# First of two mixture-of-experts layers: results stored in tile order and gathered per token, in place of scattered rows

## The chip, the cores and the metric

The kernel runs on one core of one Trainium2 chip. The metric is device microseconds of one execution. The kernel before takes 722.3 us (median of three runs, 721.96 to 725.43). All times of the trace come from one profiled execution.

## The reference, cut to what matters

The input is 8 batches of 512 tokens with 256 features, float32. Four layers follow one another, each with a residual: a scan layer (stage A below), an expert layer, a linear attention (stage B), and the same expert layer again with the same weights.

```python
x = x + scan_layer(layernorm(x))
x = x + ffn(layernorm(x), Wg, bg, We, be)
x = x + linear_attention(layernorm(x))
x = x + ffn(layernorm(x), Wg, bg, We, be)

def ffn(x, Wg, bg, We, be):                  # 8 experts, 256 -> 256, the best 2 of each token
    gate = softmax(x @ Wg + bg)
    vals, idx = top_k(gate, 2)
    gate_sparse = spread(vals, idx) / sum(vals)
    y = einsum('bsi,eoi->bseo', x, We) + be
    return einsum('bseo,bse->bso', y, gate_sparse)
```

## The kernel before, in words

**Tokens and tiles.** X holds all 32 tiles of 128 tokens in SBUF. An expert layer is done in two halves of 4 batches, so there are four passes, numbered n = 0 and 1 (first layer) and n = 2 and 3 (second layer). Each pass works on 40 tiles of 128 rows that all belong to one expert, in 5 rounds of 8 tiles, and a round in 4 pairs of tiles (`AT_ONCE` 8, `PAIRS` 4, `ROUNDS` 5).

**Routing.** While stage A (or B) still runs, the tokens of each finished batch are normalised (`route_normalise`), the logits and the two best experts are found (`route_choice`), each choice gets a row number in its expert's part of the DRAM tensor `slots` (`route_slots`), and POOL scatters the normalised rows there with indirect DMAs, 8 of 128 rows for a batch (`scatter_tile`, L979). A row is 260 numbers: 256 features and four beside them, that is the second gate, the difference of the gates, the first choice's expert, and the place where the result belongs. `count_slots` and `tile_table` (DVE) make from the counts a table of which 128 rows form each tile (`RP`, read by SP) and which expert it has (`EP`, read by PE). Routing of the last batch of a half reaches into pass 0 (or 2): `last_routing` puts its parts behind chosen pairs.

**A pass.** SP loads each tile's rows (`round_rows`, L320 to L340: one table value read for a pair, then two DMAs). PE transposes a pair (`slot_transposes`, L495), ACT copies it rounded (`slot_high`, L804), DVE makes the rest (`slot_low`, L1420), and PE multiplies by the chosen expert's weights (`slot_products`, L508 to L511). Transposes run two pairs ahead of products. DVE works out a gate and a destination for every row (`slot_gates`, L1408 to L1413), ACT scales the result out of PSUM (`slot_outputs`, L814), and POOL sends each tile with one indirect DMA to the DRAM tensor `chosen`, two places per token (`send`, L1028): 80 sends in a layer. `slot_gates` and `slot_outputs` wait for the send of the same slot in the round before (`e_sent`). Wherever PE, ACT, DVE, POOL and SP wait, they wait in the written order of their own queue.

**Coming back.** In pass 1 ACT loads `chosen` of the first half by token (`load_back`, L844) and DVE adds it to X (`add_back`, L1427). The second half is added in stage B by two accumulating DMAs for a batch from POOL (`add_first`, `add_second`, L1037 and L1045). Pass 3 adds the first half in the same way as pass 1, and the last four batches are added at the end.

**Other work in pass 0 and 1.** DVE makes the arguments of stage B's sine and cosine tables (`trig_argument`), ACT copies stage B's weights between the passes (L876) and takes the sines before the last round of pass 1 (`trig_tables`, L851), and PE turns the tables in that round (`trig_transposes`, L539). Then stage B begins with the transposes at L388.

**Stage B.** `b_body` exists for every engine. POOL's (L1095 to L1113) scatters the batch before last, takes two inverse roots on which DVE waits (L963, L1093), issues the two accumulating DMAs, and takes the root for batch b + 3.

```python
def round_rows(i, n, pads=False):            # SP, L320
    for j in range(PAIRS):
        two = sp.value_load(RP[...])
        ...                                  # waits for this pair's transposes and DVE's copy, one round back
        for v in range(2):
            sp.dma_start(XR[:, 2 * j + v, :], slots[n % 2][rows of the tile, :])
```

Of the kernel before, what the change touches and what calls it, by code (L numbers as in the profile page):

```python
# [21 lines left out]
ALU = mybir.AluOpType  # L22
ACT = mybir.ActivationFunctionType
AX = mybir.AxisListType
# [14 lines left out]
NE = 8  # L39
# [6 lines left out]
ROW = 260  # L46
R_W2, R_DW, R_E1, R_TO = D, D + 1, D + 2, D + 3
# [48 lines left out]
def build(nc, x, consts, params, win, wout, wqkvu, wo, we, biases, slots, chosen, bias_both, out):  # L96
    with ExitStack() as ctx:
# [53 lines left out]

        BACK = part(10, T, 2 * D)
# [15 lines left out]
        bias_raw, bias_hl = sb("bias_raw", [P, BIAS_W]), [sb(f"bias_hl{i}", [P, BIAS_W], F32R) for i in range(2)]  # L168
        XT = sb("XT", [P, KD, L])
        LGX, M8, MIX = sb("LGX", [P, T, LPAD]), sb("M8", [P, T, 8]), sb("MIX", [P, T, 8], U32)  # L170
        EI, GAP = sb("EI", [P, T, 2]), sb("GAP", [P, T])
        MASK, BOTH = sb("MASK", [P, T, 2, NE], BF16), sb("BOTH", [P, T, NE], BF16)
        POS, PICK, SLOT = sb("POS", [P, T, NE]), sb("PICK", [P, T, 2, NE]), sb("SLOT", [P, T, 2])
# [9 lines left out]
        CMP = [free.rearrange("p (t e) -> p t e", e=NE) for free in (work[:, 11264:11264 + TILES * NE], decay[:, 0:TILES * NE])]  # L183
        ET, SKIP, RT = sb("ET", [P, TILES]), sb("SKIP", [P, TILES]), sb("RT", [P, TILES])
        RP_f, EP_f = sb("RP_f", [1, TILES // 2]), sb("EP_f", [1, ROUNDS])

        EC, RP, EP = sb("EC", [P, 2 * TILES]), sb("RP", [1, TILES], I32), sb("EP", [1, 2 * ROUNDS], I32)
# [43 lines left out]

        back_in, back_one, back_done = sem("back_in"), sem("back_one"), sem("back_done")
        added1, added2 = ([sem(f"added{k}_{i}") for i in range(2)] for k in (1, 2))
# [51 lines left out]
        def _(sp):  # L285
# [22 lines left out]
            pairs_read = sp.alloc_register("pairs_read")  # L308
# [11 lines left out]
            def round_rows(i, n, pads=False):  # L320

                g = n * ROUNDS + i
                if pads:
                    sp.wait_ge(pad_idx, n + 2)
                for j in range(PAIRS):
                    two = sp.value_load(RP[0:1, bass.ds((n % 2) * (TILES // 2) + i * PAIRS + j, 1)], min_val=0, max_val=(1 << 18) - 1)
                    used = n or after_first(i)
                    if used:
                        sp.reg_mov(pairs_read, (g - 1) * PAIRS + j + 1)
                    for v in range(2):  # L330
                        first = sp.snap(nc.s_assert_within(((two >> 9) if v else two) & 511, 0, NE * ROOM + NE - 1,
# [7 lines left out]
                    if pads:  # L339
                        pad_slots(n + 1, j)  # L340
# [1323 lines left out]
```

## Time and profile before

| | |
|---|---|
| runs | 725.43, 721.96, 722.3 us; median 722.3 |
| profiled execution | 725.35 us, its span 723.4 us |
| busy in the span | PE 590.4, DVE 493.7, POOL 391.9, ACT 253.8 us |
| stage A | 0 to about 180 us |
| first expert layer | about 180 to 320 us |
| stage B | about 320 to 580 us |
| second expert layer | about 580 to 724 us |

Times in the rows are counted from the start of the span. In a row of a group of instructions, "busy, mean ns of one | idle before, releaser" gives the engine's idle time just before these instructions and what ended it; "issue" is time in which the engine waited for nothing that the profile shows. In a row of the timeline the bracket says the same for one instruction.

### The profile page before, as it was taken

What the parts mean: (1) busy time and instruction counts of PE and PEld (TensorE: products, weight loads), DVE (VectorE), ACT (ScalarE), POOL (GpSimd) and SP (SyncE); (2) the same over time, 40 slices, a digit from 0 to 9 for tenths busy, and PEclk for the clock granted to TensorE, in tenths of its full rate; (3) what the DMA queues carried; (4) which work ended last, traced back from release to release, by engine and by line L of the source; (5) the groups of instructions that cost most, each with busy time, mean ns of one, the idle gap of its engine ahead of it and who ended that gap; (6) DMA issues with size and microseconds to landing.
All of it is one profiled execution on the core that took longest, in us unless ns stands there. A gap on an engine that the chain in (4) does not pass through costs nothing.

```text
span 723.4 us, 14401 instructions
## 1 busy us (share of the span) xinstructions
PE 590.4 (82%) x3728; PEld 528.1 (73%) x3729; DVE 493.7 (68%) x1707; ACT 253.8 (35%) x536; POOL 391.9 (54%) x399
## 2 busy tenths in 40 slices
PE   2799888897978687779999999999988799668840
PEld 2678777786878587667888897878877599668730
DVE  4899889888658475855767767668566677345635
ACT  2544324431335263443413414132230155235420
POOL 3123677757577777860222645516234577777760
PEclk9899999998869889989999999989998699979975
DMA  9430221133656568630214324101211366668959
GB/s 320 140 101 16 74 75 60 67 119 111 179 154 193 169 158 292 195 105 1 34 26 66 81 59 82 52 16 59 67 53 46 111 188 196 189 174 264 305 178 347
DMA packets 65271, 92.60 MB, mean 128 GB/s; under 512 B 9894, under 2 KB 49713, under 8 KB 65206
## 3 DMA queue, kind: packets, MB, share of 16 engines
q1 hardware_dynamic: 41688, 41.68, 19.9%
q0 software_dynamic: 18592, 40.18, 17.5%
q10 hardware_dynamic: 4928, 9.97, 4.5%
q8 instruction: 31, 0.51, 0.3%
q14 instruction: 32, 0.26, 0.1%
HBM read 47.35 MB, written 48.62 MB: 133 GB/s over the span
## 4 chain that ended last, share of the span: by engine, by line
PE 40%; DVE 16%; issue 14%; POOL 11%; DMA 8%; SPq 3%; ACT 2%; POOLq 0%; DVEq 0%; ACTq 0%
POOL slots L979 6%; PE ps L648 5%; PE ps L430 4%; PE ps L265 3%; PE ps L267 3%; PE ps L266 3%; DMA chosen<-work,DEST 3%; PE ps L409 3%; PE ps L495 3%; PE ps L508 3%; DMA work<-slots 2%; PE ps L509 2%; PE ps L510 2%; POOL chosen L1028 2%; DVE work L1165 2%
## 5 line engine op out<-in xcount | busy, mean ns | idle before, releaser
L979 POOL DMA_INDIRECT slots<-XNR,IDX x128 | 141.1, 1102 | 115.4 <-DVE IDX L1254 81.7
L1028 POOL DMA_INDIRECT chosen<-work,DEST x160 | 169.6, 1060 | 52.8 <-issue 38.6
L814 ACT ACTIVATE work<-ps,GW 128x256 f32<-128x256 f32 x160 | 67.2, 472 | 113.8 <-PE ps L511 60.8
L495 PE MATMUL ps<-con,work 128*128 128x128 f32 x320 | 55.3, 302 | 38.6 <-DMA work<-slots 20.5
L495 PEld LDWEIGHTS ps<-con,work 128*128 128x128 f32 x320 | 39.9, 155 | 45.1 <-issue 29.0
L409 PE MATMUL ps<-wout_s,work 128*128 128x256 f32 x256 | 64.6, 402 | 0.0
L508 PE MATMUL ps<-we_h,win_h 128*128 x160 | 51.4, 321 | 8.0 <-DVE win_l L1420 8.0
L409 PEld LDWEIGHTS ps<-wout_s,work 128*128 128x128 f32 x256 | 49.8, 204 | 6.8
L508 PE MATMUL ps<-we_h,XH 128*128 x160 | 51.0, 319 | 2.7 <-DVE XL L1420 2.7
L1408 DVE TENSOR_TENSOR IND<-BESIDE,EC 128x2 f32<-128x2 f32 x80 | 12.8, 160 | 59.0 <-DMA chosen<-work,DEST 56.9
L886 ACT ACTIVATE work<-ps 128x256 f32<-128x256 f32 x32 | 12.3, 384 | 110.6 <-PE ps L616 58.8
L509 PE MATMUL ps<-we_l,win_h 128*128 x160 | 48.2, 301 | 0.0
L510 PE MATMUL ps<-we_h,win_l 128*128 x160 | 48.2, 301 | 0.0
L511 PE MATMUL ps<-be_rows,ones 128*128 x160 | 47.0, 294 | 0.0
L509 PE MATMUL ps<-we_l,XH 128*128 x160 | 46.9, 293 | 0.0
L510 PE MATMUL ps<-we_h,XL 128*128 x160 | 46.5, 291 | 0.0
L648 PE MATMUL ps<-wo_s,work 128*128 128x256 f32 x128 | 43.7, 481 | 0.8 <-DVE work L1544 0.8
L741 ACT ACTIVATE work<-ps,par 128x512 f32<-128x512 f32 x32 | 22.0, 688 | 55.5 <-PE ps L267 54.4
L1420 DVE TENSOR_TENSOR win_l<-ps,win_h 128x512 fp32r<-128x512 f32 x40 | 27.5, 687 | 20.3 <-ACT win_h L804 20.3
L430 PEld LDWEIGHTS ps<-par,XT 128*128 128x128 f32 x256 | 33.4, 210 | 10.1 <-ACT XT L728 9.9
L430 PE MATMUL ps<-par,XT 128*128 128x8 f32 x256 | 33.8, 268 | 8.0 <-ACT XT L728 8.0
L508 PEld LDWEIGHTS ps<-we_h,win_h 128*128 128x128 f32 x160 | 33.3, 208 | 9.1 <-issue 8.4
(181 smaller groups left out, 1628.4 us busy)
## 6 DMA issues: line engine op xcount, KB each, us to landing
work<-slots SPq DMA_DIRECT2D x160, 130.0 KB
work<-chosen ACTq DMA_DIRECT2D x8, 1024.0 KB
slots<-PAD SPq DMA_DIRECT2D x32, 130.0 KB
X<-chosen POOLq DMA_DIRECT2D x8, 512.0 KB, 5.9
out<-X SPq DMA_DIRECT2D x8, 512.0 KB
work<-chosen SPq DMA_DIRECT2D x4, 1024.0 KB, 8.9
X<-x SPq DMA_DIRECT2D x1, 3072.0 KB, 18.8
chosen<-work,DEST POOLq DMA_INDIRECT x160
```

What stands on the lines that cost most here:

```text
L409: pe.matmul(acc, y[:, m, t * P:(t + 1) * P], wout_s[:, m, :], start=(m == 0), stop=False)
L430: last = pe.matmul(GB[2][:, t * NE:(t + 1) * NE], XT[:, k, t * P:(t + 1) * P], wg_s[:, k * NE:(k + 1) * NE], start=(k == 0), stop=(k == KD ...
L495: last = pe.transpose(ET4[j][:, at:at + P], XR[:, 2 * j + v, c * P:(c + 1) * P], ident)
L508: pe.matmul(out_, high, we_h[:, k, bass.ds(first, D)], start=(k == 0), stop=False)
L509: pe.matmul(out_, high, we_l[:, k, bass.ds(first, D)], start=False, stop=False)
L510: pe.matmul(out_, low, we_h[:, k, bass.ds(first, D)], start=False, stop=False)
L511: last = pe.matmul(out_, ones2[:, :], be_rows[:, bass.ds(first, D)], start=False, stop=True)
L648: pe.matmul(acc, ZT[:, c, t * P:(t + 1) * P], wo_s[:, c, :], start=(c == 0), stop=False)
L814: act.mul(YO[:, s, :], GB[j % 2][:, v * D:(v + 1) * D], GW[:, s:s + 1]).then_inc(e_y, 1)
L979: pool.indirect_dma_start(out=slots[half], out_offset=bass.IndirectOffsetOnAxis(ap=IDX[parity][:, j:j + 1], axis=0), in_=XNR[parity][:, t, ...
L1028: pool.indirect_dma_start(out=chosen[half], out_offset=bass.IndirectOffsetOnAxis(ap=DEST[:, s:s + 1], axis=0), in_=YO[:, s, :], in_offset= ...
L1420: dve.tensor_tensor(EXL[j], ET4[j], EXH[j].bitcast(F32), ALU.subtract).then_inc(e_lo, 1)
```

## The change

In the first expert layer the results are no longer scaled and scattered. ACT copies a pair's results out of PSUM unscaled (`slot_results`), and after every second pair stores four tiles with one plain DMA from its own queue into the DRAM tensor `results`, in the order of the tiles (`store_quad`). DVE works out for each token and choice the row in `results` (`gather_index`, 14 instructions for a half) and keeps the two gates of each token (`GATE`). POOL fetches the rows of a batch with 4 indirect DMAs for a choice (`fetch`), and DVE multiplies by the gate and adds to X in one instruction per tile (`add_choice`, 4 for a choice). Batches 0 to 2 are fetched and added during pass 1, batch 3 at the start of stage B, batches 4 to 7 in POOL's and DVE's `b_body`, where the accumulating DMAs were. `load_back` and `add_back` remain in pass 3 alone, `slot_gates` in passes 2 and 3.

In all four passes SP reads one table value and loads four tiles for it, waiting for both pairs of a group of four before the first; `tile_table` gets three more instructions and two more steps. POOL's queue holds the scatters of batches 6 and 7 at the head of pass 0, not between the sends. DVE's and POOL's loops around these parts are written out.

```diff
@@ sync
+                for q in range(2):
+                    four = sp.value_load(RP[0:1, bass.ds((n % 2) * (TILES // 4) + i * 2 + q, 1)])
                     if used:
-                        sp.reg_mov(pairs_read, (g - 1) * PAIRS + j + 1)
+                        sp.reg_mov(quads_read, (g - 1) * PAIRS + 2 * q + 2)
+                        sp.wait_ge(tab_done, n + 1)
+                        sp.wait_ge(e_t, quads_read)
+                        sp.wait_ge(tab_done, n + 1)
+                        sp.wait_ge(e_beside, quads_read)
+                    for v in range(QUAD):
...
                     if pads:
-                        pad_slots(n + 1, j)
+                        pad_slots(n + 1, 2 * q)
+                        pad_slots(n + 1, 2 * q + 1)
@@ scalar
+            def slot_results(g, j):
+                act.wait_ge(e_mm, g * PAIRS + j + 1)
+                if after_first(g):
+                    act.wait_ge(y_stored[j // 2], g * 16)
+                act.activation(YO[:, 2 * j:2 * j + 2, :], bank2(GB[j % 2]), ACT.Copy).then_inc(e_y, 2)
+            def store_quad(i, n, q):
+                act.wait_ge(e_y, ((n * ROUNDS + i) * PAIRS + 2 * q + 2) * 2)
+                act.dma_start(by_quad[n % 2][bass.ds(i * 2 + q, 1)].squeeze(0),
+                              YO[:, QUAD * q:QUAD * (q + 1), :].rearrange("p v d -> p (v d)")).then_inc(y_stored[q], 16)
...
-                    slot_outputs(g, j)
-                    if n % 2 and more and j == PAIRS - 1:
-                        load_back(i, n)
+                    if n < 2:
+                        slot_results(g, j)
+                        if j % 2:
+                            store_quad(i, n, j // 2)
+                    else:
+                        slot_outputs(g, j)
+                    if n == 3 and more and j == PAIRS - 1:
+                        load_back(i)
@@ gpsimd
+            def fetch(b, c):
+                if c == 0 or b >= 3:
+                    for q in range(2):
+                        pool.wait_ge(y_stored[q], 16 * ROUNDS * (b // HALF + 1))
+                    pool.wait_ge(gidx_done, b // HALF + 1)
+                for t in range(T):
+                    at = 2 * (b * T + t) + c
+                    pool.indirect_dma_start(out=FETCHED[b][c][:, t, :], out_offset=None, in_=results[b // HALF],
+                                            in_offset=bass.IndirectOffsetOnAxis(ap=GIDX[:, at:at + 1], axis=0)
+                                            ).then_inc(fetched[c][b % 2], 16)
...
-            first_half(0)
-            second_half(0)
+            route_inv_std(B - 1, 0)
+            scatter(B - 2, 0, 0)
+            scatter(B - 1, 0, 1)
+            fetch(0, 0)
+            fetch(0, 1)
+            for parity in range(2):
+                pool.wait_ge(r_scattered[parity], 16 * 2 * T * (B // 2))
+            fetch(1, 0)
+            fetch(1, 1)
+            pool.wait_ge(added, 1)
+            fetch(2, 0)
+            fetch(2, 1)
+            inv_std(0, LN_B)
...
                 if has4:
-                    add_first(b + 4)
-                if has4:
-                    add_second(b + 4)
+                    if b:
+                        pool.wait_ge(added, b + 2 + 1)
+                    fetch(b + 4, 0)
+                    pool.wait_ge(added_one, b + 4)
+                    fetch(b + 4, 1)
                 if has3:
                     inv_std(b + 3, LN_B)
 
             inv_std(1, LN_B)
+            pool.wait_ge(e_mm, 2 * ROUNDS * PAIRS)
+            fetch(3, 0)
+            fetch(3, 1)
             inv_std(2, LN_B)
-            all_sent(1)
@@ vector
+                if f == 0:
+                    dve.wait_ge(bias_out, 32)
+                    dve.tensor_scalar(GATE[:, bass.ds(b * T, T), 0], XNR[parity][:, :, R_DW], 0.5, 0.5, ALU.mult, ALU.add)
+                    dve.tensor_scalar(GATE[:, bass.ds(b * T, T), 1], XNR[parity][:, :, R_DW], -0.5, 0.5, ALU.mult, ALU.add).then_inc(r_gate, 1)
...
+            def add_choice(b, c):
+                dve.wait_ge(fetched[c][b % 2], 16 * T * (b // 2 + 1))
+                if c:
+                    dve.wait_ge(added_one, b + 1)
+                elif b in (0, HALF):
+                    dve.wait_ge(r_gate, b + HALF)
+                for t in range(T):
+                    here = X[:, b * T + t, :]
+                    last = dve.scalar_tensor_tensor(out=here, in0=FETCHED[b][c][:, t, :], scalar=GATE[:, b * T + t, c:c + 1],
+                                                    in1=here, op0=ALU.mult, op1=ALU.add)
+                last.then_inc(added if c else added_one, 1)
...
@@ vector, last_routing (pass 0) and preparations (pass 1)
+                elif f == 0 and after == 9:
+                    gather_index(0)
...
+                if f == 0 and after == 15:
+                    gather_index(1)
...
-                elif after == 13:
-                    moments(0, LN_B, back_done, 1)
+                elif after in (8, 9):
+                    add_choice(0, after - 8)
+                elif after in (13, 14):
+                    add_choice(1, after - 13)
+                elif after == 16:
+                    moments(0, LN_B, added, 1)
+                elif after in (18, 19):
+                    add_choice(2, after - 18)
@@ vector, b_body
                 masked_sums(b)
                 if has1:
                     k_parts(b + 1, 0)
+                    if has3:
+                        add_choice(b + 3, 0)
...
                 if has3:
-                    if isinstance(b, int) and b + 3 < HALF:
-                        moments(b + 3, LN_B, back_done, b + 4)
-                    else:
-                        moments(b + 3, LN_B, added2[1 - parity], (((b + 3) >> 1) - 1) * 16)
+                    add_choice(b + 3, 1)
+                    moments(b + 3, LN_B, added, b + 4)
```

## Rows read from the trace of the kernel before

**Rows 1.** Busy time by stretch: us, then busy us (instructions) of each engine, PEclk, DMA share, GB/s.
```profile
180.00:256.00 76.00, 59.02 (x408) 56.30 (x408) 46.24 (x201) 30.01 (x68) 54.54 (x53) 0.81 0.59 175
256.00:320.00 64.00, 50.19 (x368) 47.43 (x368) 43.84 (x154) 31.84 (x69) 49.02 (x46) 0.91 0.66 204
...
436.00:467.00 31.00, 29.74 (x185) 26.13 (x184) 22.09 (x76) 8.80 (x21) 15.56 (x17) 0.94 0.32 70
```
**Rows 2.** Groups of POOL's instructions, 180 to 322 us.
```profile
L1028 POOL DMA_INDIRECT chosen<-work,DEST x80 | 87.2, 1089 | 26.0 <-issue 20.3 <-ACT work L814 5.7
L979 POOL DMA_INDIRECT slots<-XNR,IDX x16 | 15.5, 970 | 4.8 <-issue 4.2 <-ACT work L814 0.6
```
**Rows 3.** Who waited for whom, 180 to 320 us: total us, times, longest.
```profile
DVE IND L1408 <- DMA chosen<-work,DEST: 32.4, 13, 8.1
```
**Rows 4.** Timeline of PE in the first expert layer: start, us, line, operation.
```profile
183.93 0.56 PE L508 MATMUL ps<-we_h,XH 128*128 x1
...
186.41 0.60 PE L495 MATMUL ps<-con,work 128*128 128x128 f32 x4
...
188.50 0.60 PE L495 MATMUL ps<-con,work 128*128 128x128 f32 x4
...
204.03 0.58 PE L508 MATMUL ps<-we_h,win_h 128*128 x1 [5.68 <-DVE win_l L1420]
...
302.70 0.63 PE L495 MATMUL ps<-con,work 128*128 128x128 f32 x4 [0.37 <-issue]
...
320.07 1.07 PE L388 MATMUL ps<-con,XN 128*128 128x128 f32 x8 [2.06 <-issue]
```
**Rows 5.** The chain of waits in order of time, 175 to 210 us: start, us, what.
```profile
176.19 0.38 SPq L338
176.92 0.36 SPq L338
...
178.78 2.51 DMA work<-slots
...
207.38 3.21 PE ps L430 x16
```
**Rows 6.** Timeline of DVE, 150 to 275 us.
```profile
170.19 0.17 DVE L1287 TENSOR_TENSOR_SCAN CI<-ones_e,NT 128x8 f32<-128x8 f32 x1
170.40 0.49 DVE L1288 TENSOR_TENSOR work<-con,CI 128x320 f32<-128x320 f32 x1
...
203.02 0.68 DVE L1420 TENSOR_TENSOR win_l<-ps,win_h 128x512 fp32r<-128x512 f32 x1
```
**Rows 7.** Timeline of ACT between and at the end of passes 0 and 1.
```profile
254.71 1.06 ACT L876 ACTIVATE wq_h<-cosN 128x1024 fp32r<-128x1024 f32 x1
...
304.50 0.84 ACT L814 ACTIVATE work<-ps,GW 128x256 f32<-128x256 f32 x2 [2.78 <-issue]
...
306.29 1.15 ACT L851 ACTIVATE sinT<-work 128x512 f32<-128x512 f32 x2 [0.95 <-DVE X L1427]
```
**Rows 8.** DMA queues, 182 to 322 us: packets, MB, share of 16 engines.
```profile
q1 hardware_dynamic: 11945, 11.05, 30.1%
q0 software_dynamic: 4560, 10.53, 20.6%
```
**Rows 9.** Timeline of POOL in one period of stage B.
```profile
440.21 1.46 POOL L1037 DMA_DIRECT2D X<-chosen  x1
...
449.14 1.04 POOL L956 TENSOR_TENSOR rstd<-veps,minus_half 128x4 f32<-128x4 f32 x1
457.59 1.13 POOL L979 DMA_INDIRECT slots<-XNR,IDX  x1 [7.41 <-DVE IDX L1254]
```
**Rows 10.** Timeline of DVE in the same period.
```profile
434.09 0.76 DVE L1522 BATCH_NORM_STATS2 ostats<-ps 128x6 f32<-128x256 f32 x2 [1.02 <-PE ps L629]
...
447.25 1.29 DVE L1160 TENSOR_TENSOR XL<-ps,XH 128x512 fp32r<-128x512 f32 x2 [1.06 <-ACT XH L717]
```
**Rows 11.** The page's costliest groups: POOL's sends of both expert layers.
```profile
L1028 POOL DMA_INDIRECT chosen<-work,DEST x160 | 169.6, 1060 | 52.8 <-issue 38.6
```

More of the change, by code:

```diff
@@ L46 @@
 ROW = 260
+QUAD = 4
 R_W2, R_DW, R_E1, R_TO = D, D + 1, D + 2, D + 3
@@ L93, in shape_constants, with build @@
     return c
-def build(nc, x, consts, params, win, wout, wqkvu, wo, we, biases, slots, chosen, bias_both, out):
+def build(nc, x, consts, params, win, wout, wqkvu, wo, we, biases, slots, results, chosen, bias_both, out):
     with ExitStack() as ctx:
@@ L150, in build @@
         EXH, EXL = ([whole_[:, i, :] for whole_ in parts for i in range(KD)] for parts in ((XH, win_h), (XL, win_l)))
+        by_quad = [rows_.rearrange("(q p v) d -> q p (v d)", p=P, v=QUAD) for rows_ in results]
         BACK = part(10, T, 2 * D)
@@ L229, in build @@
             sem("e_" + n) for n in ("t", "hi", "lo", "mm", "beside", "ind", "gate1", "gate", "y"))
+        y_stored = [sem("y_stored0"), sem("y_stored1")]
+        r_gate, gidx_step, gidx_done, added_one, added = (sem(n) for n in ("r_gate", "gidx_step", "gidx_done", "added_one", "added"))
+        fetched = [[sem(f"fetched{c}_{i}") for i in range(2)] for c in range(2)]
         back_in, back_one, back_done = sem("back_in"), sem("back_one"), sem("back_done")
-        added1, added2 = ([sem(f"added{k}_{i}") for i in range(2)] for k in (1, 2))
         last_in = [sem(f"last_in{i}") for i in range(HALF)]
@@ L928, in _ @@
             high_part(0, LN_B, None, 0)
-            for s in range(AT_ONCE):
-                act.wait_ge(e_sent[s], 2 * ROUNDS * 16)
+            for q in range(2):
+                act.wait_ge(y_stored[q], 2 * ROUNDS * 16)
             kv_parts(0, range(T))
@@ L1460, in last_routing @@
                     tile_table(2 * f + 1, (after - 11,))
-                elif f == 0 and (after < 7 or after >= 15):
+                if f == 0 and after == 15:
+                    gather_index(1)
+                if f == 0 and 0 < after and (after < 7 or after >= 15):
                     trig_argument(after - 1 if after < 7 else after - 9)
@@ L1659 @@
     bias_both = nc.dram_tensor("bias_both", (2, NE * D + ROWS_W), F32, kind="Internal").ap()
+    results = [nc.dram_tensor(f"results{h}", (TILES * P, D), F32, kind="Internal").ap() for h in range(2)]
     chosen = [nc.dram_tensor(f"chosen{h}", (2 * HALF * L, D), F32, kind="Internal").ap() for h in range(2)]
-    build(nc, *args, slots, chosen, bias_both, out)
+    build(nc, *args, slots, results, chosen, bias_both, out)
     r = run_bass_kernel_spmd(nc, [arrays], core_ids=[0])
```

193 lines of the change are left out of this document (102 added, 91 removed).

## The prediction, made before the change was run

> **What bounds the kernel now.** I read the busy time by stretch first, then POOL's groups, the waits, and the timelines of each engine. In the first expert layer (about 180 to 320 us) no engine is full by share: PE is busy 59.0 of 76 and 50.2 of 64 us, POOL 54.5 and 49.0 [rows 1]. But POOL's 80 sends are 87.2 us busy and 26.0 us idle just before them, and of that idle time 20.3 us is "issue", the gap between one indirect DMA and the next; only 5.7 us is waiting for a result. With the 16 scatters (15.5 and 4.8 us) this is 133.5 of some 140 us [rows 2]. So POOL issues back to back, a send costs (87.2 + 20.3) / 80 = 1.34 us, and the others wait for it: DVE 32.4 us for landed sends [rows 3], and PE once 5.68 us at 204.03 for DVE, which had waited for a send [rows 4]. Undisturbed, a pair of tiles takes PE 188.50 - 186.41 = 2.09 us [rows 4], 83.6 us for 40 pairs. In stage B it is PE that is full (29.74 of 31 us a batch), while POOL is busy 15.56 and DVE 22.09 [rows 1]. The second layer's sends keep their price: 169.6 - 87.2 = 82.4 us busy for the other 80 [rows 2, 11].
>
> **Passes 0 and 1, step by step.** The 80 sends go. In their place POOL gets 24 fetches in pass 1, 8 at the start of stage B and 32 in it. No fetch is in the trace; the nearest row is the send, an indirect DMA of 128 rows of the same width, so I take 1.34 us. A scatter costs (15.5 + 4.2) / 16 = 1.23 us, the lower end; for the upper end I take twice the send, 2.7, since nothing here shows an indirect read. With POOL free, PE's pace should decide. Pass 0: first product at 183.93, the first pair to 186.4, 19 pairs of 2.09 = 39.7, the last batch's logits 3.21 [rows 5] and its 8 transposes 1.2 (twice a pair's 0.60 [rows 4]): 230.5.
>
> Pass 0 gets new DVE work. `gather_index` has 11 small instructions at 0.21 us (170.19 to 170.40) and three on 256 elements, at most 0.49 like the one on 320 [rows 6]: 3.8 us, once behind pair 9 and once behind pair 15, both between routing parts and in front of the next `slot_low` of 0.68 [rows 6]. DVE prepares two pairs ahead, 4.2 us, and the first burst comes beside `route_choice` and `route_slots`. I take 2.5 us of PE stall; ends 0 and 7.6. The 4 gate instructions saved per pair give DVE the room to catch up. The slots' padding now stands four DMAs at a time between SP's loads, 4 x 0.73 (176.19 to 176.92 [rows 5]) = 2.9 us; rows lie ready ahead, so I take 1, ends 0 and 2.9. Pass 0 ends at 234.0.
>
> Before pass 1's first product ACT copies two weight chunks of 1.06 [rows 7] and twice 0.6 for a result and the next pair, DVE takes 0.68 [rows 6], PE's transposes 0.6: 4.6 us, to 238.6. The scatters of batch 7 no longer wait behind sends: 8 x 1.23 + landing, from DVE's pair 10 on, are done before that. From there to the transposes at 302.70 [rows 4] lie 16 pairs, 33.4 us, and I add 3 for waits on transfers and the lower clock after them (0.91 and 0.81 were granted in the two stretches [rows 1]); ends 0 and 12 (first rival). The end of the pass, 302.70 to 320.07 [rows 4], is 17.4 us now: the sines on ACT (306.29) and two sets of table transposes take turns with the last products. In it ACT waits 2.78 us at 304.50 for nothing that the profile shows [rows 7], which I read as a landed send; that goes, the rest stays: 14.6. Sum 234.0 + 4.6 + 33.4 + 3 + 14.6 = 289.6 instead of 320.07.
>
> Are the fetches in time? The last store of pass 0 is issued at about 235 and landed by 238.5 (a load lands in 2.51 [rows 5]). Batch 0 is fetched to 249.2, batch 1 to 259.9, in SBUF at 262.4; DVE asks for it behind pair 13, at 265.8. Batch 2 waits for batch 0's sum (pair 9, about 260), is issued by 270.7, landed at 273.2, and is asked for behind pair 18, in the slow last round, after 277. So the cover is 3 to 4 us, and gone if a fetch costs over 1.55. Behind the waiting add stands DVE's `slot_low`, and behind that PE.
>
> **Other parts.** Each batch's routing in stage A gets two small DVE instructions (`GATE`), at most 0.21 each: 3.4 us for 8 batches, lower end 0; DVE's neighbours there are longer, so 1.0. `tile_table` gets three, 0.6 us, on the path to both layers' first rows: 1.2. One result copy of 512 columns for two of 256, and a store issued for each four tiles, keep ACT far below PE's pace (it was busy 30.0 of 76 us [rows 1]). DVE's loops that are now written out I price at nothing; each turned once.
>
> Stage B: after its last scatter POOL issues the accumulating DMAs at 440.21, ends its root at 450.2, and idles 7.41 us until 457.59 [rows 9]. Eight fetches of 1.34 end at 450.9, the root at 452.8: hidden under that idle time, and uncovered once a fetch costs (457.6 - 440.2 - 1.9) / 8 = 1.9. DVE gets 2 x 4 gated adds a batch; four of 256 are 1024 elements, 1.29 us like L1160's two of 512 [rows 10]. The first four stand where DVE waits 1.02 for PE anyway (434.09), the others where it waits 1.06 for ACT (447.25) [rows 10]. 0.3 us a batch is left, 1.5 for five; ends 0 and 12.9. The second layer keeps its sends, so its coarser loads cost nothing while POOL paces it.
>
> Saved: 320.07 - 289.6 = 30.5, less 1.0, 1.2 and 1.5: 27 us. The profiled execution took 725.35 (span 723.4), 3 above the median of 722.3; the same 27 from the median gives **695**.
>
> **Rivals.** First, transfers take POOL's place. The row loads' queue has 30.1% of 16 engines over 140 us for 74 loads and 8 paddings, 0.51 us each; POOL's has 20.6% for 96 indirect DMAs, 0.30 each [rows 8]. A pair now needs two loads (1.02) and half a store (two tiles, 0.60 to 1.02), a fetch 0.30 to 0.51. While fetches come every 1.34 us, a pair takes 1.62 / (1 - 0.22) = 2.08 us by the lower prices, which just fits, and 2.04 / (1 - 0.38) = 3.3 by the upper ones. Then the 32 us of fetches hold 9.7 pairs, not 15.3, and 12 us are lost: 695 + 12 = 707. For it speaks that everything of one layer now moves in some 108 us; against it, that POOL's writes were cheap. The Trainium skill, page "DMA: Bandwidth & Descriptors", section "Issuing engines are not separate DMA queues", says that DMAs from all engines share the same 16 DMA engines, and that issuing from several saves only sequencer time, usually small beside the transfer. By that rule the move to ACT's queue buys little and this rival decides; the rows disagree on "small" for POOL, 1.34 us of issue against 0.30 of transfer [rows 2, 8].
>
> Second, loads by fours come too late. SP starts a group only when its second pair is transposed; then 3 pairs, 6.3 us, remain until the first pair's new rows are used. The value and first DMA take about 0.8 (estimated from one DMA every 0.73), the second 0.73, landing 2.51 [rows 5]: 4.0, slack 2.3. SP waits for DVE's copy of the gate columns too, so a lag of DVE over 2.3 us stalls PE. If each of 20 groups loses 1 us: 715. PE's remaining waits would be on row loads; then the layer stays paced by others and most of what the change is for is lost.
>
> Third, slower than before: an indirect read costs twice the send, 2.7 us. Batch 2 then lands at 238.5 + 24 x 2.7 + 2.5 = 305.8 instead of by 277, 29 us later, DVE's queue holding back `slot_low`; in stage B the root for batch b + 3 comes 8 x (2.7 - 1.9) = 6 us late four times, 24 more. 695 + 53 = 748. It turns slower from 2.2 us on: 24 x (2.2 - 1.55) + 4 x 8 x (2.2 - 1.9) = 25 of the 27. For it speaks only that no such read is in the trace; against it, that sends and scatters, with the same 128 rows to address, mean 1.09 and 0.97 us busy [rows 2].
>
> **How the numbers follow.** The forecast gets 0.67, its own range 684 (no stall in pass 0 or 1, no cost elsewhere) to 703. Transfers get 0.17, late groups 0.09, slow reads 0.04; 0.03 is left for a time within 0.5%, 3.6 us, about what a measurement of this kernel can tell from no change. The range 683 to 710 holds the forecast and the transfers and leaves out some 0.15. Faster by over 0.5%: 0.67 + 0.17 + 0.09 = 0.93; same 0.03; slower 0.04.
>
> **What would show it.** In the profile after: no L1028 in the first layer, 2.1 us between pairs in both passes, stage B's first transposes near 291 us; fetches at 1.2 to 1.4 us; DVE not waiting in `add_choice`; a period of stage B still 31 us. A PE idle mostly for row loads, with a DMA share near 1 in pass 1, speaks for the transfers; with a share as before, for late groups. Long waits of DVE for fetched rows, or POOL's root late in stage B, speak for slow reads. The prediction is wrong if the layer still lasts over 125 us, or if stage B or the second layer grows by more than 5.

## The result: 703.7 us, 20 less, and the profile after

The changed kernel takes 703.74 us (median of four runs, 702.65 to 708.45) against 723.87 for the kernel before on the same chip: a ratio of 0.9733 (95% interval 0.9676 to 0.979). The profiled execution took 704.15 us, its span is 702.3. The forecast was 695 us, its range 683 to 710.

Stages by PE's timeline: from the first transposes of expert rows to stage B's first transposes (297.12), from there to the second layer's first transposes (553.26), and to the end of the span.

| us | start | first layer | stage B | second layer |
|---|---|---|---|---|
| before | 180.1 | 140.0 | 257.1 | 146.3 |
| after | 181.3 | 115.9 | 256.1 | 149.0 |

The first layer gives 24 us and the second layer takes 2.7 back; stage B moves by 0.9. The busy time by stretch answers to [rows 1]:

```profile
181.00:256.00 75.00, 64.73 (x496) 62.16 (x497) 51.34 (x172) 32.67 (x57) 27.39 (x28) 0.91 0.74 232
256.00:297.00 41.00, 34.61 (x283) 32.84 (x281) 27.27 (x73) 20.81 (x37) 16.93 (x18) 1.00 0.70 237
...
417.00:448.00 31.00, 30.25 (x187) 26.42 (x186) 25.50 (x85) 9.07 (x21) 24.37 (x23) 0.94 0.22 70
```

In the first layer POOL is now busy 27.39 of 75 us where it was 54.54 of 76; the mean DMA share rose from 0.59 to 0.74. POOL's groups, 180 to 300 us, stand where [rows 2] had 80 sends:

```profile
L1075 POOL DMA_INDIRECT work<-results,decay x16 | 17.9, 1119 | 27.2 <-issue 20.8 <-DVE X L1395 6.4
L1014 POOL DMA_INDIRECT slots<-XNR,IDX x16 | 16.1, 1006 | 22.5 <-DVE IDX L1291 18.1 <-issue 4.5
L1075 POOL DMA_INDIRECT XNR<-results,decay x8 | 7.6, 946 | 2.4 <-issue 2.4
```

Between fetches the gap is still 0.30 us, so one costs 1.25 ((7.6 + 2.4) / 8); the rest of the idle time is POOL waiting for work. The DMA queues, 181 to 297 us (packets, MB, share of 16 engines), against [rows 8]; q1 carries SP's loads and paddings, q10 ACT's stores, q0 POOL's indirect DMAs:

```profile
q1 hardware_dynamic: 12251, 11.33, 35.8%
q10 hardware_dynamic: 2815, 10.29, 22.4%
q0 software_dynamic: 1949, 5.33, 14.0%
```

PE's transposes and SP's issues around the end of pass 0, from the timelines (SP's rows are merged: start, length, how many):

```profile
222.82 0.95 PE L512 MATMUL ps<-con,work 128*128 128x128 f32 x4 [2.73 <-issue]
...
226.49 0.60 PE L512 MATMUL ps<-con,work 128*128 128x128 f32 x4
...
230.40 0.63 PE L512 MATMUL ps<-con,work 128*128 128x128 f32 x4 [1.66 <-DMA work<-slots]
...
240.16 0.63 PE L512 MATMUL ps<-con,work 128*128 128x128 f32 x4 [1.51 <-DMA work<-slots]
...
243.82 1.09 PE L512 MATMUL ps<-con,work 128*128 128x128 f32 x4 [1.94 <-DMA work<-slots]
247.34 0.60 PE L512 MATMUL ps<-con,work 128*128 128x128 f32 x4
```

```profile
200.08 20.77 SPq L353 DMA_DIRECT2D work<-slots  x15
222.06 4.11 SPq L333 DMA_DIRECT2D slots<-PAD  x4
227.31 2.42 SPq L353 DMA_DIRECT2D work<-slots  x4
230.55 3.52 SPq L333 DMA_DIRECT2D slots<-PAD  x4
236.84 43.17 SPq L353 DMA_DIRECT2D work<-slots  x40
```

Numbering the 40 pairs of the layer from 0, PE waits at 222.82 for pair 16, at 230.40 for pair 18 and at 240.16 for pair 20, the first of pass 1. (The stretch from the last pairs of pass 0 to the first three transposes of pass 1 is called the refill below.) Pair 16's rows, issued at 218.47, were late because of DVE: at the head of the last round SP stands until DVE has written the counts for the paddings (`pad_idx`), and then needs pair 13's gate columns; both were written by 217.22. SP's waits, 205 to 240 us (total us, times, longest):

```profile
SPq L342 <- DVE USED L1305: 3.5, 1, 3.5
```

Pair 18's rows are issued at 227.31, behind four paddings of 4.11 us; pass 1's first rows at 236.84, behind the other four and their landing. The busy time by stretch there, from both sides of pair 16's wait:

```profile
218.00:222.00 4.00, 2.09 (x16) 1.75 (x14) 3.76 (x11) 1.51 (x3) 2.94 (x4) 1.00 0.66 180
222.00:226.00 4.00, 3.18 (x16) 3.21 (x17) 3.29 (x18) 0.60 (x1) 3.08 (x4) 0.62 0.98 366
```

From 222 to 226 the DMA share is 0.98: scatters, paddings and stores come together. After PE's idle 2.73 us the granted clock of this stretch is 0.62, between the two levels of 1.2 and 2.4 GHz, and the next transposes come 3.67 us on instead of 2.09.

### The profile page after: what moved, and what is told of

It reads as the page before. It is cut to its first block, busy times and chain, and to the rows that moved or that the text cites. A ratio compares the mean times of both kernels' runs of the same rounds, so it can differ in the third digit from the quotient of the medians.

```text
span 702.3 us, 13851 instructions
## 1 busy us (share of the span) xinstructions
PE 582.7 (83%) x3728; PEld 520.1 (74%) x3729; DVE 496.8 (71%) x1659; ACT 245.3 (35%) x496; POOL 373.5 (53%) x375
## 4 chain that ended last, share of the span: by engine, by line
PE 39%; DVE 17%; issue 12%; POOL 10%; DMA 9%; SPq 4%; ACT 4%; ACTq 0%; POOLq 0%; DVEq 0%
POOL slots L1014 5%; PE ps L665 5%; DMA work<-slots 4%; PE ps L447 3%; PE ps L280 3%; PE ps L512 3%; PE ps L525 3%; DMA work<-chosen 3%; PE ps L281 3%; PE ps L282 3%; PE ps L426 3%; PE ps L526 3%; PE ps L527 3%; DVE work L1196 2%; SPq L353 2%
## 5 line engine op out<-in xcount | busy, mean ns | idle before, releaser
L1063 POOL DMA_INDIRECT chosen<-work,DEST x80 | 81.7, 1022 | 30.0 <-issue 17.1
L844 ACT ACTIVATE work<-ps,GW 128x256 f32<-128x256 f32 x80 | 33.6, 471 | 55.7 <-PE ps L528 30.9
L525 PE MATMUL ps<-we_h,win_h 128*128 x160 | 49.7, 310 | 2.7 <-ACT work L844 2.7
L526 PE MATMUL ps<-we_l,win_h 128*128 x160 | 46.4, 290 | 0.0
L527 PE MATMUL ps<-we_h,win_l 128*128 x160 | 46.2, 289 | 0.0
L1504 DVE TENSOR_TENSOR XL<-ps,XH 128x512 fp32r<-128x512 f32 x40 | 27.5, 687 | 25.5 <-ACT XH L821 23.9
L1196 DVE TENSOR_TENSOR_SCAN work<-decay,work 128x512 f32<-128x512 f32 x32 | 38.2, 1213 | 1.4 <-ACT work L762 1.4
L989 POOL TENSOR_SCALAR veps<-mv 128x4 f32<-128x4 f32 x16 | 3.8, 237 | 64.8 <-DVE mv L1174 64.7
L828 ACT ACTIVATE work<-ps 128x512 f32<-128x512 f32 x40 | 23.9, 597 | 38.1 <-PE ps L528 25.5
```

Source lines behind the costliest of these rows:

```text
L525: pe.matmul(out_, high, we_h[:, k, bass.ds(first, D)], start=(k == 0), stop=False)
L526: pe.matmul(out_, high, we_l[:, k, bass.ds(first, D)], start=False, stop=False)
L527: pe.matmul(out_, low, we_h[:, k, bass.ds(first, D)], start=False, stop=False)
L844: act.mul(YO[:, s, :], GB[j % 2][:, v * D:(v + 1) * D], GW[:, s:s + 1]).then_inc(e_y, 1)
L1063: pool.indirect_dma_start(out=chosen[half], out_offset=bass.IndirectOffsetOnAxis(ap=DEST[:, s:s + 1], axis=0), in_=YO[:, s, :], in_offset= ...
L1196: dve.tensor_tensor_scan(SG[:, m, :], decay[:, :], XG[:, m, :], 0.0, ALU.mult, ALU.add).then_inc(a_scan, 1)
```

## The experiments

For each kernel the table has the median, the ratio to the kernel before, run beside it on the same chip, with its 95% interval, and the lengths of the first and second layer in its one profile. Versions are compared by the ratio, as they ran on different chips.

| kernel | median | ratio | first layer | second |
|---|---|---|---|---|
| after | 703.74 | 0.9733 (0.9676 to 0.979) | 115.9 | 149.0 |
| e1_pair_waits | 701.52 | 0.9688 (0.9646 to 0.973) | 116.0 | 145.7 |
| e2_index_spread | 702.62 | 0.9721 (0.9679 to 0.9763) | 113.5 | 146.4 |
| e3_both | 699.95 | 0.9669 (0.9621 to 0.9717) | 115.6 | 145.1 |
| e4_fours_alone | 728.90 | 1.0069 (1.0025 to 1.0112) | 143.1 | 148.7 |
| e5_pads_last | 698.19 | 0.9635 (0.9588 to 0.9683) | 110.8 | 148.0 |
| e6_two_reads | 718.50 | 0.9907 (0.9877 to 0.9937) | 130.1 | 148.6 |
| e7_stores_twice | 721.96 | 0.9960 (0.9924 to 0.9995) | 135.7 | 148.0 |
| e8_no_way_back | 701.35 | 0.9703 (0.965 to 0.9757) | 114.0 | 148.1 |
| e9_pads_two_queues | 698.84 | 0.9635 (0.9597 to 0.9674) | 114.0 | 146.0 |
| e10_rows_alone | 690.49 | 0.9523 (0.9486 to 0.956) | 106.8 | 145.7 |
| e11_turns_out | 695.42 | 0.9631 (0.956 to 0.9701) | 109.3 | 145.5 |
| e12_pads_last_turns_out | 697.56 | 0.9598 (0.9561 to 0.9635) | 112.8 | 145.0 |

**Loads by fours, and the index burst.** e1 lets SP wait for one pair of a group, issue its two loads, and only then wait for the other; e2 spreads `gather_index`, for the first half of the batches behind pairs 2, 3 and 7 of pass 0, for the second behind pairs 4, 5 and 6 of pass 1; e3 is both; e4 puts the loads by fours, and nothing else, into the kernel before.

```diff
@@ e1, sync, round_rows
                     for v in range(QUAD):
+                        if used and v % 2 == 0:
+                            sp.reg_mov(quads_read, (g - 1) * PAIRS + 2 * q + v // 2 + 1)
+                            sp.wait_ge(tab_done, n + 1)
+                            sp.wait_ge(e_t, quads_read)
+                            sp.wait_ge(tab_done, n + 1)
+                            sp.wait_ge(e_beside, quads_read)
@@ e2, vector: three parts of gather_index, in pass 0 and in pass 1
-                elif f == 0 and after == 9:
-                    gather_index(0)
+                if f == 0 and after in (2, 3, 7):
+                    gather_index(0, (2, 3, 7).index(after))
...
+                elif after in (4, 5, 6):
+                    gather_index(1, after - 4)
```

> The changed kernel, but SP, with one table value read for four tiles as before, waits for the first pair's transposes and gate columns before the first two loads and for the second pair's before the other two. Theory (loads by fours come late): the stall of 2.7 us on PE late in pass 0 and the slower clock behind it shrink, the first expert layer (first transposes near 181 us to stage B's first transposes, 115.9 us in the changed kernel) gets 3 to 6 us shorter, and the second layer (149.0 us) loses 2 to 3 us: some 697 to 700 us in all. Rival (transfers set the pace): within 1.5 us of the changed kernel in both layers. Rival (DVE's index work alone is late): the first layer within 1.5 us.

> The changed kernel, but the index work on DVE is cut in three parts, for the first half behind pairs 2, 3 and 7 of pass 0, for the second half behind pairs 4, 5 and 6 of pass 1, in place of two bursts of 3.3 us behind pairs 9 and 15 of pass 0. Theory (DVE's lag reaches SP through the gate columns, since SP loads by fours): the stall of 2.7 us before pair 16 of pass 0 goes, pass 0 ends 3 to 5 us earlier, pass 1 is as before: 699 to 702 us. Rival (transfers): no part of the first layer moves by over 1.5 us. The second layer is untouched in every theory.

> Both edits together. If lag and groups are one mechanism, the gain in the first layer is that of the better one, 3 to 6 us, and the second layer's 2 to 3 us come on top: 696 to 699 us. If they are two, the gains add up to 6 to 9 us in the first layer: 693 to 697 us.

> The kernel before, with nothing of the change but the loads by fours (one table value for four tiles, one wait for both pairs, paddings four at a time, three more table instructions). Theory (POOL's sends pace both layers and cover later loads in part): slower than the kernel before by 2 to 5 us, 2 to 3 of them in the second layer, whose sends find no result at a place or two. Rival (POOL hides all of it): within 1 us. The gain of the change then comes from the results' way alone.

e1 left the first layer where it was (116.0), against its theory, and took 3.3 us from the second. At pair 16 it could not act: SP's wait for the padding counts stands in front of both pairs' rows and lasted 4.8 us (e1, SP's waits, 205 to 240 us), so that pair 16's rows were asked for at 218.08, in the changed kernel at 218.47:

```profile
SPq L342 <- DVE USED L1305: 4.8, 1, 4.8
```

POOL's waits in the second layer, 553 to 704 us, show the gain there, first the changed kernel, then e1:

```profile
POOL chosen L1063 <- ACT work L844: 12.9, 24, 4.8
```

```profile
POOL chosen L1063 <- ACT work L844: 6.7, 22, 0.3
```

One wait of 4.8 us for a result is gone: POOL had run dry at 653.45, in the round after pass 3's refill. Over all kernels with loads by fours the six with waits for whole groups (after, e2, e4, e6, e7, e8) have second layers of 146.4 to 149.0, mean 148.1, the seven with waits for pairs 145.0 to 148.0, mean 145.9. The two sets overlap, and e2, whose second layer has the changed kernel's code, lies 2.6 us below it: one profile alone shows nothing of this size, only the means do. e4 agrees from the other side: loads by fours alone cost the kernel before 3.1 us in the first layer, 2.4 in the second, and 0.69% of its time. e2 gave 2.4 us of the first layer, less than expected, and e3 none, which met neither of its two expectations: PE's wait for pair 16 went, and pair 18's grew to 5.44 us, since its rows stood behind paddings. So the burst's stall was real, and covered another.

**The paddings.** e5 is e3 with all eight paddings of the last round, and SP's wait for their counts, behind both groups of loads.

```diff
@@ e5, sync, round_rows
-                    if pads:
-                        pad_slots(n + 1, 2 * q)
-                        pad_slots(n + 1, 2 * q + 1)
+                if pads:
+                    sp.wait_ge(pad_idx, n + 2)
+                    for pair_of_experts in range(NE // 2):
+                        pad_slots(n + 1, pair_of_experts)
```

> The version with both earlier edits, and SP's eight padding DMAs of the last round of pass 0 (and 2) behind both groups of row loads, not four behind each. Theory: the first four paddings (3.6 us at 219.5 and a wait for values) hold up the last group of rows, so that PE waits 5.4 us at 229.1 for pair 18, and the second four hold up pass 1's first loads, issued at 234.45 when the last padding has landed. Then PE's wait for pair 18 falls below 1.5 us, pass 1's first loads are issued 2 to 3 us earlier, at about 232, and the first layer takes about 111.5 us in place of 115.6; the time is about 696 in place of 700. Rival (loads land late because of the stores and other transfers, and the paddings only stand by): PE's waits for rows stay near 11 us in sum, the layer at 114.5 or more.

The first layer fell to 110.8, as the theory had it. Pair 18's rows are asked for at 217.13, in e3 at 224.08 (SP's timelines, two rows of e3, then one of e5):

```profile
219.50 3.59 SPq L333 DMA_DIRECT2D slots<-PAD  x4
224.08 2.83 SPq L353 DMA_DIRECT2D work<-slots  x4
```

```profile
217.13 3.20 SPq L351 DMA_DIRECT2D work<-slots  x4
```

In e5's timeline of PE pass 0 now runs through (pairs 18 and 19), and the whole wait is at the first pair of pass 1:

```profile
223.14 0.60 PE L511 MATMUL ps<-con,work 128*128 128x128 f32 x4
225.33 0.60 PE L511 MATMUL ps<-con,work 128*128 128x128 f32 x4
235.94 1.09 PE L511 MATMUL ps<-con,work 128*128 128x128 f32 x4 [5.04 <-DMA work<-slots]
```

Pair 0 to pair 19 takes 43.0 us (182.32 to 225.33), in the changed kernel 51.6 (181.25 to 232.81) and in e3 51.5: nearly all of the 8.6 us comes with the step from e3 to e5. The wait for counts that moved with the paddings is not what gave it, as PE does not wait for pair 16 in e3 either. Of the 8.6 us only 5.3 reach pair 20. From 218 to 226 all 16 engines are full (e5, busy time by stretch):

```profile
218.00:222.00 4.00, 4.00 (x37) 4.00 (x36) 3.42 (x15) 2.10 (x5) 3.08 (x4) 1.00 0.99 344
222.00:226.00 4.00, 4.00 (x36) 3.95 (x35) 3.79 (x14) 2.01 (x4) 1.71 (x2) 1.00 1.03 366
```

**Who pays for transfers.** e6 adds a small second read behind each fetch of pass 1, e7 stores every group twice, e8 leaves out fetches and additions, and e10 is e5 without them and with stores of 8 numbers in 1024. In e8 and e10 X lacks the first layer's results.

```diff
@@ e6, gpsimd, fetch
+                    if b < 3:
+                        pool.indirect_dma_start(out=again()[:, (2 * b + c) * T + t, :], out_offset=None, in_=by_eight[b // HALF],
+                                                in_offset=bass.IndirectOffsetOnAxis(ap=GIDX[:, at:at + 1], axis=0)
+                                                ).then_inc(read_again, 16)
@@ e7, scalar, store_quad
+                act.dma_start(by_quad_2[n % 2][bass.ds(i * 2 + q, 1)].squeeze(0),
+                              YO[:, QUAD * q:QUAD * (q + 1), :].rearrange("p v d -> p (v d)")).then_inc(y_stored[q], 16)
@@ e8 and e10: no fetch, no add_choice
-                    add_choice(b + 3, 1)
-                    moments(b + 3, LN_B, added, b + 4)
+                    moments(b + 3, LN_B, gidx_done, 1)
@@ e10, scalar, store_quad
-                              YO[:, QUAD * q:QUAD * (q + 1), :].rearrange("p v d -> p (v d)")).then_inc(y_stored[q], 16)
+                              YO[:, QUAD * q, 0:8]).then_inc(y_stored[q], 16)
```

> The changed kernel, and behind each of the 24 fetches of pass 1 a second indirect read with the same indices, of 8 numbers for each row in place of 256, whose data nobody uses: twice the indirect DMAs, nearly the same bytes. Theory (what paces POOL is the issue of an indirect DMA, 0.95 us busy and 0.30 between two): POOL needs about 2.5 us for each fetch, batch 1 lands at about 286 and batch 2 at about 306, where DVE asks for them at about 278 and 286; the first layer gets 15 to 20 us longer (about 131 to 136), the time about 720. This is also what my third rival needed, so its price per us of fetch is measured. Rival (an indirect DMA's time goes by its bytes, a small one is nearly free): layer and time move by less than 3 us.

> The changed kernel with each group of four results stored twice, to a second DRAM tensor as well: 20 more DMAs of 512 KB from ACT's queue in the first layer, 10.5 MB, which at the store queue's share (22.0% of 16 engines over 120 us for 20) are 26 us of all engines. Theory (transfers do not set the pace, the first layer waits for latency, paddings and PE): the first layer gets 0 to 4 us longer, all of it waits for rows or for the last store before the fetches. Rival (transfers took POOL's place, the first rival of the prediction): 10 us or more longer, in every round of both passes, pairs at 2.7 us or more.

> The changed kernel without the 64 fetches and without the additions (fetch, add_choice): the first layer's results are made, stored and dropped, X lacks them. Theory: in the changed kernel the way back lies almost wholly beside other work; without it the first layer is 0 to 3 us shorter (transfers of 5 MB fewer, DVE's 24 additions of 0.48 gone) and stage B 0 to 2 us. Rival (the fetches or additions hold up pass 1, so that the missing 7 us of the forecast went there): the first layer is 4 to 8 us shorter, about 109 to 112.

> The version with all paddings behind both groups (first layer 110.8 us), without fetches and additions, and with each store of a group cut to 8 of 1024 numbers a partition: of the first layer's transfers only the scatters, the paddings and the row loads are left; X lacks the first layer's results. It asks what transfers of results cost beside those of rows. Theory (little: PE, the paddings' landing and the turns of the loop are left): the first layer takes 107.5 to 110 us. Rival (at a DMA share of 0.88 in pass 1 the row loads wait for the results' transfers): 106 us or less, and no wait for rows over 0.3 us in pass 1.

e6 came out as the theory had it, a little under its lower edge. The 24 reads of 32 bytes a row (L1082) cost POOL what those of 1 KB cost (L1078; POOL's groups, 182 to 318 us):

```profile
L1082 POOL DMA_INDIRECT XT<-results,decay x24 | 24.0, 999 | 7.3 <-issue 7.3
L1078 POOL DMA_INDIRECT work<-results,decay x16 | 16.6, 1039 | 22.0 <-issue 21.7 <-DVE mv L1182 0.3
...
L1078 POOL DMA_INDIRECT XNR<-results,decay x8 | 8.5, 1066 | 2.4 <-issue 2.4
```

and DVE's additions of batches 1 and 2 wait (timeline, two of the four waits):

```profile
288.58 1.67 DVE L1403 SCALAR_TENSOR_TENSOR X<-XNR,bias_or_gates,X 128x256 f32<-128x256 f32 x4 [7.01 <-DMA XNR<-results,decay]
...
308.93 1.67 DVE L1403 SCALAR_TENSOR_TENSOR X<-work,bias_or_gates,X 128x256 f32<-128x256 f32 x4 [8.53 <-DMA work<-results,decay]
```

The layer is 14.2 us longer and stage B 2.8. In the changed kernel the same 24 additions wait 0.1 us in all. e8 agrees: without the way back the layer is 1.9 us shorter and stage B 1.5.

In e7 the theory fell. 20 more stores cost 19.8 us, 1 us each. Their queue's share, 116 us at 22.4% (26 us of all engines), became 135.7 at 38.3% (52), so of 26 us added 20 were paid. The rival's size came, not its form: the cost does not lie in every pair (31 to 33 stand 2.10 us apart) but in waits at some. Queue and PE's waits in e7, 182 to 318 us:

```profile
q10 hardware_dynamic: 5603, 20.45, 38.3%
```

```profile
PE ps L513 <- DMA work<-slots: 17.3, 8, 6.3
PE ps L513 <- issue: 8.6, 5, 3.4
```

In the changed kernel these two are 8.9 and 3.7 us (181 to 297), so 13.3 of the 19.8 us stand in them.

e10 asks it downwards: without the results' transfers the layer goes from 110.8 to 106.8, between the two expectations, and PE's wait for rows, behind the layer's first transposes, from 6.0 to 3.6 us. Of the 4 us 2.3 us come from the refill (pair 19 to 20: 8.3 for 10.6) and 2.9 from the 18 pairs up to pair 38 (40.1 for 43.0); 1.3 are lost elsewhere. I read this as a first layer that stands at the edge of what the DMA engines give: added transfers cost nearly their whole time, taking all results away gives back 4 us. The 4 us are the weaker half, as e10 also drops POOL's fetches and DVE's additions, and profiles of the same code lie up to 2.7 us apart (e9 and e11 below).

**Two queues, the turns, and all together.** e9 is e3 with pass 0's paddings divided, two behind each group on SP, four on ACT behind pairs 12 and 14; e11 is e9 with PE's rounds of pass 1 written out; e12 is e5's order in pass 0 alone, with e11's edit to PE.

```diff
@@ e9, scalar, last_routing
+                elif f == 0 and after in (12, 14):
+                    act.wait_ge(pad_idx, 2)
+                    pad_slots(act, 1, after - 11)
@@ e11, tensor, experts
+                    if n == 1:
+                        for i in range(1, ROUNDS - 1):
+                            round_(i, n, True)
+                    else:
-                    with pe.Fori(1, ROUNDS - 1) as i:
-                        round_(i, n, True)
+                        with pe.Fori(1, ROUNDS - 1) as i:
+                            round_(i, n, True)
```

> The version with waits per pair and the index burst spread out, and in pass 0 the eight paddings divided: SP issues two behind each group of the last round's loads, ACT two behind pair 12 and two behind pair 14 (ACT's stores take 0.33 us each on its queue). Pass 2 keeps all eight on SP, four behind each group. Theory (paddings hold up first pair 18's rows, then pass 1's first rows): SP is done with them at about 223, the scatters of batch 7 land at about 227, pass 1's first loads go at 227 to 228 and not at 232.8, its first transposes come at about 230.5 and not at 235.9; the first layer takes 105 to 106 us, the second about 145, the time is about 691. Rival (between the passes it is transfers that are late): the first transposes come at 234 or later, the layer stays at 109 or more.

> The version with the paddings on two queues, and PE's three rounds 1 to 3 of pass 1 written out in place of the loop. In pass 1 of the changed kernel, and of the kernel before, the transposes at each turn of a round (pairs 26, 30, 34, 38) come 2.5 to 3.1 us behind the ones ahead, not 2.1, with a wait that the trace puts down to issue, DVE or rows, in pass 0, which is written out, 2.1 to 2.3. Theory (the turn of PE's loop costs it): these four fall to 2.3 or less, the first layer gets 1.5 to 2.5 us shorter than without this edit. Rival (DVE's or ACT's own loop, or rows, are late at the turn): less than 0.7 us.

> All that helped in one version: waits per pair, the index burst spread out, in pass 0 all eight paddings on SP behind both groups of the last round's loads, in pass 2 four behind each group as in the changed kernel, PE's three rounds of pass 1 written out. Theory (at 218 to 226 us the 16 DMA engines are full, share 0.95 to 1.03, so that what is asked for first decides, and rows must stand ahead of paddings; PE's turns cost up to 2 us; in pass 2 paddings behind cost the second layer 2 to 3 us): PE waits for rows in pass 0 under 0.5 us after the start, the first layer takes about 109 us (110.8 less up to 2), the second 145 to 146, the time is about 693, 0.957 of the kernel before. Rival (with two queues the layer took 114.0 and 109.3 by chance, and the order of the paddings does not matter): a wait of 3 to 5 us for pair 18, the first layer at 112 or more.

e9 missed by 8 us, and its rival came true: the layer takes 114.0, pass 1's first transposes come at 237.70. SP's issues in e9:

```profile
219.57 1.09 SPq L307 DMA_DIRECT2D slots<-PAD  x2
221.56 3.11 SPq L353 DMA_DIRECT2D work<-slots  x4
226.35 1.52 SPq L307 DMA_DIRECT2D slots<-PAD  x2
232.62 17.57 SPq L353 DMA_DIRECT2D work<-slots  x17
```

The last paddings were issued by 227.87, 1.4 us sooner than in e5 (229.27), and pass 1's rows were still asked for only at 232.62, where e5 did it at 232.81: from the last padding to the first load lie 4.8 us and not 3.5 (in the changed kernel 2.8, 234.07 to 236.84). The trace puts most of it down to the landing: SP's wait ended by `slots<-PAD` is 3.8 us in e9, 2.7 in e5, 1.9 in the changed kernel. The scatters of batch 7, for which SP waits at the same place, had landed before 228 in e9 and e5. And pair 18's rows, asked for at 221.56, let PE go on at 227.62, after a wait of 3.23 us, with the DMA share at 1.01. A second queue did not help here, where the engines behind it are full.

e11: a turn is where PE's loop goes back for its next round. Of the pairs 26, 30, 34 and 38 only 30 and 34, at the turns inside the loop, come late in the changed kernel and in all its versions with PE's loop. Pair 34 stands 2.79 to 2.91 us behind 33 in nine of these ten (all but e7, 3.70), and 2.53 (e11) and 2.10 (e12) where the rounds are written out: 0.3 to 0.8 us for that turn, not the 2.3 or less for all four that was expected. Pair 30 waits for rows there (2.99 in e11, 4.29 in e12), so its part stays open. Of the 4.7 us between e9 and e11, 2.7 stand ahead of pair 20, where the two kernels are the same; so most of it is spread and not the edit.

e12 had pass 0 free of waits, as e5, but a longer gap behind it, 11.6 us, and a first layer of 112.8: not the 109 of the theory, and the rival's length without the rival's wait for pair 18. PE and SP in e12:

```profile
225.10 0.60 PE L516 MATMUL ps<-con,work 128*128 128x128 f32 x4
236.73 1.09 PE L516 MATMUL ps<-con,work 128*128 128x128 f32 x4 [6.08 <-DMA work<-slots]
```

```profile
221.17 7.57 SPq L333 DMA_DIRECT2D slots<-PAD  x8
233.58 28.66 SPq L353 DMA_DIRECT2D work<-slots  x27
```

Here 4.8 us lie between the last padding and the first load (228.74 to 233.58), 1.3 more than in e5, and 3.4 of them are SP's wait for the landing. This stretch is 2.5 to 2.8 in e3 and the changed kernel, 3.5 in e5 and 4.8 to 4.9 in e9, e11 and e12. In e10, which is e5 without the results' transfers, it is 2.3, with 1.4 of waiting, so traffic has a part in it; what else has stays open. The first layers of e5, e9, e11 and e12 differ by 5 us, and which is best can't be told from one profile of each. By the ratio e12's 0.9598 is the lowest among the versions that compute everything; its interval lies below that of the changed kernel and overlaps those of e5, e9 and e11. e10's second layer of 145.7, with e5's code there, speaks against my expectation in e12 that paddings behind the loads cost the second layer 2 to 3 us.

## Why the prediction was right, and which steps were off

**Right: POOL.** Its 80 sends set the first layer's pace; with them gone it idles there, and the layer falls by 24.1 us. The loads by fours, which came with the change, have no part in that, as alone they cost this layer 3.1 us (e4). What DVE's fewer gate instructions and ACT's larger copies gave is not separated, as no run takes the sends alone away. A fetch is an indirect DMA like a send: 1.25 us against 1.34 taken. Batches 1 and 2 are added without a wait, so the cover held, and e6 shows what its loss costs: the third rival's mechanism, with 14.2 us for 24 x 1.3 us more on POOL.

**Right: the last round.** From the first transposes of pair 38 to stage B it took 14.45 us, 14.6 predicted.

**Mis-sized: the end of pass 0.** Forecast, with the 1.6 us of the start, were 235.6 for the last result and 240.2 for pass 1; the last result's copy ended at 239.3, and pass 1 was filled at 243.8. Of the two stalls in the sum the bursts of `gather_index` were well sized: 2.5 us taken, 2.73 waited for pair 16, 2.4 of the layer in e2. It is the second rival's mechanism, at this one place: DVE's copy of pair 13's gate columns came at 217.07, 3.9 us behind its transposes. The step that failed is 1 us for the paddings, since "rows lie ready ahead". SP may ask for pair 18's rows only behind pair 14's transposes, and there the paddings stood ahead of them: without the burst PE still waits 5.44 us for pair 18 (e3), and with paddings last pass 0 is 8.6 us shorter than in the changed kernel (e5), where 3.5 were allowed for both.

**Right by luck: the refill.** The 4.6 us came out by size (239.3 to 243.8), not by their working. They were engine work alone, and in the trace PE waits there for rows that SP asks for only when the last padding has landed (1.51 us at 240.16, 1.94 at 243.82). In e5, whose last result's copy ends at 231.6, the same stretch takes 8.5 us, to 240.1.

**Mis-sized: 16 pairs of pass 1.** 38.9 us (243.82 to 282.67), 36.4 predicted. The start costs 1.4 (247.34 less 243.82, for 2.09), at a granted clock of 0.56 from 243.8 to 247.3, near the lower of the two levels. The turn at pair 34 costs 0.3 to 0.8 by e11 and e12; short waits for rows and DVE make up the rest.

**Wrong: "its coarser loads cost nothing while POOL paces it".** The second layer lost 2.7 us. Waits by pairs give back 2.2 on the mean, and e4 shows the loads by fours to cost the kernel before 5 us in all, 2.4 of them in the second layer: POOL paces the layer only as long as it has results ready, and a group that starts late empties it once.

**Better than predicted: stage B,** 0.9 us shorter where 1.5 longer was forecast. The working of the 1.5 has a slip: 1.29 less 1.02 and 1.29 less 1.06 make 0.5 us a batch, 2.5 for five, not 0.3 and 1.5. The period's work for DVE grew from 22.09 to 25.50 [rows 1], beside a PE that is busy 30.25 of 31 us. Without the way back stage B is 1.5 us shorter still (e8), so the cost was there; what gave the 2.4 us that hid it no run shows, and with the changed kernel's code in stage B e7 took 254.9 and e9 257.7.

The sum: the first layer is 5.9 us behind its forecast (297.1 for 291.2), the second layer 2.1, stage B is 2.4 better. So 5.6 of the 27 us are missing, and the profiled execution's gain is 21.2.

**The first rival** got 0.17 as a pace of all pairs. As a pace it is refuted: from pair 23 to 38, while fetches run, pairs in pass 1 are 2.1 to 3.1 us apart, 2.4 on the mean, not 3.3. As a jam, that is transfers that meet in a short stretch, I take it to be what the first layer lost most to: a DMA share of 0.98 for 4 us at the end of pass 0, in e5 of 0.99 to 1.03 for 8, the order of the paddings (4.8 us of the layer from e3 to e5), and the prices of e7 and e10. How much of each single wait it makes is not separated. The Trainium skill, "DMA: Bandwidth & Descriptors", section "Issuing engines are not separate DMA queues", says that DMAs of all engines interleave on the same 16. Here e9 agrees: paddings on ACT's queue ended SP's issues 1.4 us sooner and the rows came no sooner. The same section of the Trainium skill calls the issue time saved by several engines usually small beside the transfer. For POOL this case differs, and the measurement decides: the layer's 24 us came when POOL no longer made 80 issues of 1.34 us each [rows 2].

## What to carry to other kernels

When the engine that issues DMAs stops being the bound, look at once for the stretch where bursts meet: the mean share (0.74) hid 4 to 8 us at about 1.0. There the order of issue counted most: put what PE needs next ahead of what is needed later. A wait for the whole of a larger group takes the slack of its first half; put the wait in front of what needs it. A stall that is removed is worth only what the next wait behind it leaves: 8.6 us in pass 0 became 5.3 at the start of pass 1.

## What the hardware showed unexpectedly

An indirect read of 32 bytes a row kept POOL busy 999 ns, one of 1 KB a row 1039 and 1066 (e6): thirty-two times the bytes, 4 to 7% more. A transfer asked for while all 16 engines are full lands late in a measure that varies: SP waited for the last of eight paddings 1.9 us in the changed kernel, 2.7 in e5, 3.4 in e12 and 3.8 in e9, and 1.4 in e10, where the results' transfers are missing. And one turn of PE's instruction loop cost 0.3 to 0.8 us (pair 34, two versions without the loop against nine with it).
